# A gather in five groups of fields: the last two groups of a tile hold six and one in place of five and two

## The chip, the cores and the metric

The kernel runs on one core of a Trainium2 chip. The metric is the device time of one execution in microseconds (us). Below, PE is TensorE (PEld its weight loads), DVE is VectorE, ACT is ScalarE, POOL is GpSimd, and SP is the queue that issues plain DMAs.

## The reference

A recommendation model: 26 embedding tables are gathered by id, two layers of field interactions follow (CIN), then a small dense network. All is float32, with a batch of 512 rows.

```python
e = jnp.stack([tbl_0[ids[:, 0]], tbl_1[ids[:, 1]], ..., tbl_25[ids[:, 25]]], axis=1)   # (512, 26, 32)
def _cin_layer(x_prev, x0, W, b):
    return jnp.einsum('bik,bjk,hij->bhk', x_prev, x0, W) + b[None, :, None]
x1 = _cin_layer(e, e, W1, b1)          # W1 (128, 26, 26)
x2 = _cin_layer(x1, e, W2, b2)         # W2 (128, 128, 26)
z = jnp.sum(jnp.concatenate([x1, x2], axis=1), axis=-1)     # (512, 256)
h = jnp.concatenate([z, dense_ctx], axis=1)                 # (512, 272)
h = jnp.maximum(h @ W_top1 + b_top1, 0.0)                   # 512 wide
h = jnp.maximum(h @ W_top2 + b_top2, 0.0)                   # 256 wide
y = h @ W_top3                                              # (512, 1)
```

## The kernel before

**Tiles.** The batch is worked off in four tiles t = 0 to 3 of 128 rows. For each tile, the kernel needs the products of all pairs of fields, summed over the embedding against each third field. Both CIN layers are then weighted sums of these numbers, with weights that are built once, during tile 0.

**Gather.** POOL issues one indirect DMA for each field of each tile, 104 in all, in the order of `GROUPS` (L222). No issue waits for anything but the ids, so POOL runs through them from start to end. A group g holds the fields f0 to f1 − 1, and its semaphore `field_in[t][g]` counts 16 for each of its gathers.

**DVE, `group(t, g)` (L426).** It waits until all fields of the group have landed (L428), transposes them into `eT` with one instruction (L431, 32 elements a field), and then forms, with one instruction a field m, the products of m with other fields (L442) into `pairs`. For a field m below 14 these are the fields up to m; from 14 on they are the fields m to 25, so field m has 26 − m products of 32 elements. Groups from field 14 on are worked off from the highest field down; they come in the order (21, 26), (16, 21), (14, 16) because the products of field m need all higher fields.

**ACT, `spread(t, g)` (L239).** After the transpose of the group (`et_ready`), four copies (L252), one for each quarter of the partitions, lay the fields out on a block diagonal, `e_diag`.

**PE, `turns(t)` (L601).** It waits for all groups of the tile, `pairs_ready` of DVE and `diag_ready` of ACT, and then runs eight turns of matmuls (L588, L596) over `pairs` and `e_diag`. ACT (`save_first`, L260 and L262) and DVE (`save_second`, L538 to L542) empty the banks. Then follow `dense_part`, `z_sums` (L609), `h1_sums` (L637), `h2_sums` (L649) and `y_sums` (L659) of the tile, each with copies of ACT between them (`save_z`, `save_h1`, `save_h2`, `save_y`, L294), and then the turns of the next tile.

**Order by hand.** Each engine's order is that of the code. On DVE, tile 0's groups stand between the sums that build the weights (`two_high`, `two_low` with L479, then L474 and L488), and the groups of tile t + 1 stand behind tile t's `save_second`. In tile 0:

```python
group(0, 2)
two_low(8, A)
group(0, 3)
two_low(3, 8)
group(0, 4)
two_low(0, 3).then_inc(wsym_part, 1)
```

On ACT, `spread(0, 3)` and `spread(0, 4)` stand behind the last copies of F (L320) and weights (L332). In tile 0, ACT also empties the second banks and copies weights (L337, L364), and PE waits for L364 before it transposes the weights (L672). For the tiles 1 to 3, ACT's order is: `spread(t, 0)`, `spread(t, 1)`, `save_z(t-1)`, `save_h1(t-1)`, `spread(t, 2)`, `save_h2(t-1)`, `save_y(t-1)`, `spread(t, 3)`, `spread(t, 4)`, and then the tile's `save_first`.

Of the kernel before, what the change touches and what calls it, by code (L numbers as in the profile page):

```python
# [43 lines left out]
ONES = BBS + NB * NB  # L44
FW = ONES + 1

GROUPS = [(0, 9), (9, 14), (21, 26), (16, 21), (14, 16)]
NG = len(GROUPS)
TURN = 4
TURNS = STEPS // TURN  # L50
# [20 lines left out]
def program(nc, ids, tables, dense, W1, b1, W2, b2, Wt1, bt1, Wt2, bt2, Wt3, y):  # L71
# [3 lines left out]
    with ctx:  # L75
# [136 lines left out]
        def _(pool):  # L212
# [6 lines left out]
            for t in range(TILES):  # L219
                for g, (f0, f1) in enumerate(GROUPS):  # L220
                    for f in range(f0, f1):
# [6 lines left out]
        def _(act):  # L228
# [10 lines left out]
            def spread(t, g):  # L239

                f0, f1 = GROUPS[g]
                act.wait_ge(et_ready, NG * t + g + 1)
# [152 lines left out]
        def _(dve):  # L395
# [30 lines left out]
            def group(t, g):  # L426
                f0, f1 = GROUPS[g]
                dve.wait_ge(field_in[t][g], 16 * (f1 - f0))  # L428
                if t and g == 0:
                    dve.wait_ge(diag_ready, NG * t)  # L430
                nc.vector.transpose(eT[:, :, f0:f1].rearrange("p b f -> p f b"),  # L431
                                    rows[:, t, f0 * EMB:f1 * EMB].rearrange("p (f k) -> p f k", k=EMB)
                                    ).then_inc(et_ready, 1)
                dve.wait_ge(et_ready, NG * t + g + 1)
                if t >= 2 and g == 0:
                    dve.wait_ge(t_done[1], TURNS * (t - 1))
                for m in range(f0, f1) if f0 < A else reversed(range(f0, f1)):
                    if m < A:
                        r, a0, a1 = (AA0 + tri(m) if m < CUT else ROWS0 + tri(m) - tri(CUT)), 0, m + 1
                    else:  # L440
                        r, a0, a1 = bb_row(m), m, FIELDS
                    last = nc.vector.tensor_tensor(  # L442
                        pairs[t % 2][:, :, r:r + a1 - a0], eT[:, :, a0:a1],
                        eT[:, :, m:m + 1].to_broadcast([P, STEPS, a1 - a0]), ALU.mult)
                last.then_inc(pairs_ready, 1)
# [269 lines left out]
```

## Time and profile before

| | |
|---|---|
| time, median of 3 runs (lowest, highest) | 179.32 us (178.56 to 179.96) |
| time of the profiled execution | 177.48 us |
| its span, first to last instruction | 175.7 us |
| PE busy | 141.7 us (81%) |
| POOL busy | 108.7 us (62%), gathers issued from 3.62 to 143.01 us |
| DVE busy | 96.5 us (55%) |
| ACT busy | 92.9 us (53%) |
| mean granted clock of PE | 0.942 |

A timeline row gives the start, the time taken, the engine, the line and the operation. In a tile name, `region` stands for the buffers shared by several tiles: for odd t, `pairs` and `e_diag` lie in `region1` and are printed as `region`. Sizes are partitions x elements. What stands in brackets is how long the engine sat idle before, and what ended that by the profile; several semaphores waited for at one place are put down to one. Busy shares are averages over stages with different limits, so the starts of the tiles are to be read one by one.

### The profile page before, as it was taken

What the parts mean: (1) busy time and instruction counts of PE and PEld (TensorE: products, weight loads), DVE (VectorE), ACT (ScalarE), POOL (GpSimd) and SP (SyncE); (2) the same over time, 40 slices, a digit from 0 to 9 for tenths busy, and PEclk for the clock granted to TensorE, in tenths of its full rate; (3) what the DMA queues carried; (4) which work ended last, traced back from release to release, by engine and by line L of the source; (5) the groups of instructions that cost most, each with busy time, mean ns of one, the idle gap of its engine ahead of it and who ended that gap; (6) DMA issues with size and microseconds to landing.
All of it is one profiled execution on the core that took longest, in us unless ns stands there. A gap on an engine that the chain in (4) does not pass through costs nothing.

```text
span 175.7 us, 3014 instructions
## 1 busy us (share of the span) xinstructions
PE 141.7 (81%) x1089; PEld 123.1 (70%) x1089; DVE 96.5 (55%) x305; ACT 92.9 (53%) x316; POOL 108.7 (62%) x110
## 2 busy tenths in 40 slices
PE   0069999960999398995599999569999946999994
PEld 0066433420999377994599999469999936999993
DVE  5883668639985139880055794505589261553010
ACT  0238999994499647328524463843446384341031
POOL 3777777877797777777777777777777740000000
PEclk9999999996599969999699999969999996999999
DMA  4991010000100110001000110000011000000000
GB/s 117 359 273 22 11 19 11 7 12 13 18 4 11 30 27 17 11 15 15 11 17 15 19 34 11 15 15 11 19 19 34 11 13 4 0 0 13 17 0 2
DMA packets 8109, 5.59 MB, mean 32 GB/s; under 512 B 4477, under 2 KB 7565, under 8 KB 7966
## 3 DMA queue, kind: packets, MB, share of 16 engines
q0 software_dynamic: 3328, 1.71, 6.4%
q1 hardware_dynamic: 2862, 3.31, 5.9%
q10 hardware_dynamic: 1904, 0.38, 1.4%
q8 instruction: 8, 0.13, 0.3%
q14 instruction: 7, 0.06, 0.1%
HBM read 4.93 MB, written 0.00 MB: 28 GB/s over the span
## 4 chain that ended last, share of the span: by engine, by line
POOL 59%; issue 18%; PE 15%; DMA 3%; DVE 2%; POOLq 1%; ACT 1%; ACTq 0%
POOL rows L222 59%; PE p_t L588 5%; PE p_z L609 4%; PE p_t L596 3%; DVE region L442 2%; DMA rows<-in_tbl,idx 1%; DMA idx<-in_ids 1%; POOLq L75 1%; PE p_x L649 1%; PE p_h L637 1%; PE p_z L649 1%; DVE eT L431 0%; PE p_x L609 0%; PE p_x L659 0%; PE p_h L616 0%
## 5 line engine op out<-in xcount | busy, mean ns | idle before, releaser
L222 POOL DMA_INDIRECT rows<-in_tbl,idx x104 | 108.0, 1038 | 33.5 <-issue 31.4
L609 PE MATMUL p_z<-region 124*128 124x128 f32 x256 | 29.5, 276 | 0.2
L260 ACT COPY region<-p_t 124x352 f32<-124x352 f32 x32 | 14.4, 451 | 28.7 <-PE p_t L588 28.6
L609 PEld LDWEIGHTS p_z<-region 124*128 124x128 f32 x256 | 28.9, 192 | 0.7 <-issue 0.7
L588 PE MATMUL p_t<-e_diag,pairs 128*124 128x108 f32 x128 | 19.6, 303 | 8.4 <-ACT e_diag L252 5.5
L538 DVE COPY L<-p_t 74x208 f32<-74x208 f32 x24 | 8.9, 371 | 31.6 <-PE p_t L596 31.6
L588 PEld LDWEIGHTS p_t<-e_diag,pairs 128*124 128x124 f32 x128 | 17.7, 215 | 9.5 <-issue 9.5
L588 PE MATMUL p_t<-region 128*124 128x108 f32 x128 | 19.3, 300 | 6.0 <-issue 3.0
L588 PEld LDWEIGHTS p_t<-region 128*124 128x124 f32 x128 | 17.3, 211 | 6.5 <-issue 3.2
L431 DVE STREAM_TRANSPOSE eT<-rows 128x160 f32<-128x160 f32 (+2 forms) x20 | 9.8, 491 | 15.3 <-DMA rows<-in_tbl,idx 15.1
L442 DVE TENSOR_TENSOR region<-eT 128x32 f32<-128x32 f32 (+13 forms) x52 | 16.9, 393 | 0.3
L442 DVE TENSOR_TENSOR pairs<-eT 128x32 f32<-128x32 f32 (+13 forms) x52 | 16.8, 391 | 0.3
L252 ACT COPY e_diag<-eT 32x160 f32<-32x160 f32 (+2 forms) x40 | 14.3, 357 | 2.1 <-DVE eT L431 1.8
L252 ACT COPY region<-eT 32x160 f32<-32x160 f32 (+2 forms) x40 | 14.3, 357 | 0.4
L580 PE MATMUL p_t<-S,region 128*128 128x509 f32 x28 | 13.4, 594 | 0.4 <-ACT region L320 0.4
L596 PE MATMUL p_t<-e_diag,pairs 128*74 128x72 f32 x128 | 12.1, 242 | 0.0
L596 PE MATMUL p_t<-region 128*74 128x72 f32 x128 | 12.1, 242 | 0.0
L596 PEld LDWEIGHTS p_t<-e_diag,pairs 128*74 128x74 f32 x128 | 11.3, 160 | 0.0
L596 PEld LDWEIGHTS p_t<-region 128*74 128x74 f32 x128 | 11.3, 160 | 0.0
L570 PE MATMUL p_t<-ident,region 128*128 128x128 f32 x16 | 3.0, 349 | 10.2 <-DMA region<-in_L_rec_W 10.2
L270 ACT ACTIVATE z<-p_z,bias_k 128x128 f32<-128x128 f32 x4 | 1.5, 368 | 18.1 <-PE p_z L609 18.1
L580 PEld LDWEIGHTS p_t<-S,region 128*128 128x128 f32 x28 | 5.2, 190 | 6.9 <-issue 4.9
(90 smaller groups left out, 211.2 us busy)
## 6 DMA issues: line engine op xcount, KB each, us to landing
region<-in_L_rec_W SPq DMA_DIRECT2D x1, 1664.0 KB, 8.8
rows<-in_tbl,idx POOLq DMA_INDIRECT x104, 2.4
wt<-in_W_top SPq DMA_DIRECT2D x2, 512.0 KB
w<-in_L_rec_W ACTq DMA_DIRECT2D x1, 338.0 KB, 5.5
gmix<-L SPq DMA_DIRECT2D x4, 56.0 KB
gmix<-L SPq DMA_DIRECT2D x4, 30.0 KB
gmix<-L SPq DMA_DIRECT2D x4, 28.0 KB
idx<-in_ids SPq DMA_DIRECT2D x1, 52.0 KB, 2.6
```

Source lines behind the costliest of these rows:

```text
L222: pool.indirect_dma_start(rows[:, t, f * EMB:(f + 1) * EMB], None, tables[f], bass.IndirectOffsetOnAxis(ap=idx[:, t, f:f + 1], axis=0),).t ...
L252: last = nc.scalar.copy(e_diag[t % 2][part, :, q, slot(f0):slot(f1)], eT[part, :, f0:f1])
L260: nc.scalar.copy(T[0:ROWS0, t % 2, 0:LONG, cols].rearrange("p s (b q) -> p s b q", q=QUADS), sums[0:ROWS0, 0:LONG, :, :])
L431: nc.vector.transpose(eT[:, :, f0:f1].rearrange("p b f -> p f b"), rows[:, t, f0 * EMB:f1 * EMB].rearrange("p (f k) -> p f k", k=EMB)).the ...
L442: last = nc.vector.tensor_tensor(pairs[t % 2][:, :, r:r + a1 - a0], eT[:, :, a0:a1], eT[:, :, m:m + 1].to_broadcast([P, STEPS, a1 - a0]), ...
L538: nc.vector.tensor_copy(L[0:ROWS1, :, cols].rearrange("p s (b q) -> p s b q", q=QUADS), sums[0:ROWS1, A - CUT:SINGLES1, :, :])
L570: last = nc.tensor.transpose(p_w2[i % 4][:, (j - j0) * P:(j - j0 + 1) * P], w2[:, :, j], ident[:, :])
L580: nc.tensor.matmul(p_f[n % 4][:, 0:FW], w2T[:, j, :], S[:, :], start=True, stop=True).then_inc(f_done, 1)
L588: last = nc.tensor.matmul(p_t[0][k % 2][0:ROWS0, b * w:(b + 1) * w].rearrange("p (q j) -> p q j", q=QUADS), pairs[t % 2][:, s, 0:ROWS0], e ...
L596: last = nc.tensor.matmul(p_t[1][k % 2][0:ROWS1, b * w:(b + 1) * w].rearrange("p (q j) -> p q j", q=QUADS), pairs[t % 2][:, s, ROWS0:PAIRS ...
L609: last = nc.tensor.matmul(out, w, x, start=(n == 0), stop=(n == len(terms) - 1))
L649: last = nc.tensor.matmul(h2_sum(c), wt2[:, k, c * P:(c + 1) * P], h1[:, k, :], start=(k == 0), stop=(k == TOP1 // P - 1))
```

## The change

Only the table of groups changes. Field 15 leaves the last group of each tile and joins the one before it, so the last two groups are (15, 21) and (14, 15).

```diff
-GROUPS = [(0, 9), (9, 14), (21, 26), (16, 21), (14, 16)]
+GROUPS = [(0, 9), (9, 14), (21, 26), (15, 21), (14, 15)]
```

POOL issues as many gathers as before. Within the last seven of a tile, the fields were 16, 17, 18, 19, 20, 14, 15 and are now 15, 16, 17, 18, 19, 20, 14.

DVE in tile 0, at `group(0, 3)` between `two_low(8, A)` and `two_low(3, 8)`, before (`eT` and `pairs` as above; L479 is a sum of weights, the last size is the number of fields or columns):

```order
L431 STREAM_TRANSPOSE eT<-rows 128x5x32
L442 TENSOR_TENSOR pairs<-eT 128x32x6
L442 TENSOR_TENSOR pairs<-eT 128x32x7
L442 TENSOR_TENSOR pairs<-eT 128x32x8
L442 TENSOR_TENSOR pairs<-eT 128x32x9
L442 TENSOR_TENSOR pairs<-eT 128x32x10
L479 TENSOR_TENSOR region<-region 128x18x8
```

DVE at the same place of the changed kernel:

```order
L431 STREAM_TRANSPOSE eT<-rows 128x6x32
L442 TENSOR_TENSOR pairs<-eT 128x32x6
L442 TENSOR_TENSOR pairs<-eT 128x32x7
L442 TENSOR_TENSOR pairs<-eT 128x32x8
L442 TENSOR_TENSOR pairs<-eT 128x32x9
L442 TENSOR_TENSOR pairs<-eT 128x32x10
L442 TENSOR_TENSOR pairs<-eT 128x32x11
L479 TENSOR_TENSOR region<-region 128x18x8
```

The transpose takes six fields, and the product of field 15 (11 fields wide) stands ahead of the five L479 sums.

DVE in tile 0, some rows later, at `group(0, 4)`, as a difference of the two kernels:

```order
 L479 TENSOR_TENSOR region<-region 128x22x4
-L431 STREAM_TRANSPOSE eT<-rows 128x2x32
-L442 TENSOR_TENSOR pairs<-eT 128x32x11
+L431 STREAM_TRANSPOSE eT<-rows 128x32
 L442 TENSOR_TENSOR pairs<-eT 128x32x12
 L479 TENSOR_TENSOR region<-region 128x23x3
```

The last transpose takes one field and has one product behind it. In the tiles 1 to 3 the two groups change in the same way, with nothing between them.

ACT in tiles 1 to 3, here tile 2, around `spread(2, 3)` and `spread(2, 4)` (`x4` are the four copies of one call):

```order
 L289 ACTIVATE region<-p_z,bias 128x128
 L294 COPY yrow<-p_x 1x128
-L252 COPY e_diag<-eT 32x32x5 x4
-L252 COPY e_diag<-eT 32x32x2 x4
+L252 COPY e_diag<-eT 32x32x6 x4
+L252 COPY e_diag<-eT 32x32 x4
 L260 COPY region<-p_t 124x22x16
```

The same eight copies stand at the same place, four of them a field wider and four a field narrower. PE, POOL and SP have the same rows as before.

## Rows read from the trace of the kernel before

**Rows 1.** the page, part 4: shares of the span in the last chain, by line
```profile
POOL rows L222 59%; PE p_t L588 5%; PE p_z L609 4%; PE p_t L596 3%; DVE region L442 2%; DMA rows<-in_tbl,idx 1%; DMA idx<-in_ids 1%; POOLq L75 1%; PE p_x L649 1%; PE p_h L637 1%; PE p_z L649 1%; DVE eT L431 0%; PE p_x L609 0%; PE p_x L659 0%; PE p_h L616 0%
```

**Rows 2.** timeline at tile 3's start: start us, us, engine, line, op, tiles, count
```profile
142.22 0.48 DVE L431 STREAM_TRANSPOSE eT<-rows 128x160 f32<-128x160 f32 x1 [5.03 <-DMA rows<-in_tbl,idx]
143.45 0.26 ACT L294 COPY yrow<-p_x 1x128 f32<-1x128 f32 x1 [0.69 <-PE p_x L659]
143.61 2.68 ACT L252 COPY region<-eT 32x160 f32<-32x160 f32 x8
144.74 1.00 DVE L442 TENSOR_TENSOR region<-eT 128x352 f32<-128x352 f32 x2
146.39 1.89 PE L588 MATMUL p_t<-region 128*124 128x108 f32 x8 [2.98 <-DVE region L442]
```

**Rows 3.** timeline at the start of tile 2's turns, ACT and PE
```profile
113.02 2.67 ACT L252 COPY e_diag<-eT 32x160 f32<-32x160 f32 x8
115.79 1.96 PE L588 MATMUL p_t<-e_diag,pairs 128*124 128x108 f32 x8 [2.97 <-issue]
```

**Rows 4.** timeline of DVE, ACT and PE ahead of tile 0's turns
```profile
38.16 0.48 DVE L431 STREAM_TRANSPOSE eT<-rows 128x160 f32<-128x160 f32 x1 [4.75 <-DMA rows<-in_tbl,idx]
38.68 1.77 DVE L442 TENSOR_TENSOR pairs<-eT 128x192 f32<-128x192 f32 x5
40.37 1.56 DVE L479 TENSOR_TENSOR region<-region 128x144 f32<-128x144 f32 x5
41.85 0.29 DVE L431 STREAM_TRANSPOSE eT<-rows 128x64 f32<-128x64 f32 x1
42.17 1.24 ACT L252 COPY e_diag<-eT 32x64 f32<-32x64 f32 x4 [1.76 <-DVE eT L431]
43.56 1.96 PE L588 MATMUL p_t<-e_diag,pairs 128*124 128x108 f32 x8 [5.46 <-ACT e_diag L252]
```

**Rows 5.** timeline of POOL: gathers 24 and 25, in tile 3 gathers 102 and 103
```profile
35.80 0.94 POOL L222 DMA_INDIRECT rows<-in_tbl,idx  x1 [0.30 <-issue]
37.05 0.95 POOL L222 DMA_INDIRECT rows<-in_tbl,idx  x1 [0.30 <-issue]
...
139.56 0.94 POOL L222 DMA_INDIRECT rows<-in_tbl,idx  x1 [0.30 <-issue]
140.81 0.95 POOL L222 DMA_INDIRECT rows<-in_tbl,idx  x1 [0.30 <-issue]
```

**Rows 6.** by line and shape: count | busy us, mean ns of one | idle before
```profile
L431 DVE STREAM_TRANSPOSE eT<-rows 128x160 f32<-128x160 f32 x12 | 5.8, 480 | 13.4 <-DMA rows<-in_tbl,idx 13.4
L252 ACT COPY e_diag<-eT 32x160 f32<-32x160 f32 x24 | 8.3, 344 | 0.2
L252 ACT COPY e_diag<-eT 32x288 f32<-32x288 f32 x8 | 3.6, 449 | 0.1
L252 ACT COPY e_diag<-eT 32x64 f32<-32x64 f32 x8 | 2.4, 301 | 1.9 <-DVE eT L431 1.8
L442 DVE TENSOR_TENSOR pairs<-eT 128x352 f32<-128x352 f32 x4 | 2.1, 523 | 0.1
L431 DVE STREAM_TRANSPOSE eT<-rows 128x64 f32<-128x64 f32 x4 | 1.2, 294 | 0.3 <-DMA rows<-in_tbl,idx 0.2
```

**Rows 7.** timeline of PE behind tile 0's turns
```profile
59.61 0.62 PE L672 MATMUL p_w<-ident,region 128*124 128x128 f32 x4 [2.59 <-ACT region L364]
```

**Rows 8.** windows: length, busy us (x) of PE, PEld, DVE, ACT, POOL; PEclk, DMA, GB/s
```profile
43.50:48.30 4.80, 4.74 (x32) 4.77 (x33) 4.77 (x32) 2.12 (x10) 3.58 (x5) 0.59 0.10 16
113.00:115.80 2.80, 0.01 (x1) 0.04 (x1) 0.00 (x0) 2.60 (x9) 2.19 (x3) 0.99 0.08 17
115.80:118.90 3.10, 3.10 (x18) 3.10 (x19) 0.04 (x1) 0.57 (x2) 2.26 (x3) 0.50 0.09 11
118.90:128.80 9.90, 9.90 (x112) 9.90 (x112) 6.01 (x21) 3.71 (x13) 7.57 (x8) 0.99 0.08 15
```

**Rows 9.** timeline of POOL: a long gather issue in tile 1
```profile
47.77 3.91 POOL L222 DMA_INDIRECT rows<-in_tbl,idx  x1 [0.31 <-issue]
```

## The prediction

> **What bounds the kernel now.** I read the profile in this order: the chain that ended last, then the timeline where the turns of a tile start, then the waits of DVE for gathers, then the grouped rows for prices.
>
> The chain by line puts 59% of the span on the gather issues of POOL [rows 1]. Read alone, this says that the last gather sets the end. The timeline shows something else. At the start of tile 3's turns [rows 2], DVE had finished the last products at 144.74 + 1.00 = 145.74, but PE began at 146.39. What ended just before that is ACT: its eight diagonal copies (`spread` of the last two groups) ran from 143.61 to 146.29, 0.10 us before PE. They followed without a gap on `save_y` of tile 2 (143.45), which waited for PE. So tile 3 starts when ACT has come through `save_y` and 2.68 us of copies, and the gathers were just in time. Tile 2 is the same: copies 113.02 to 115.69, PE at 115.79 [rows 3]. Hence tiles 1 to 3 are a ring of PE and ACT, from one tile's turns over its sums and `save_y` to the next one's turns, 30.60 us from tile 2 to tile 3. Whatever delays the ring's entry in tile 0 is carried to the end.
>
> The entry does hang on a gather [rows 4]. In tile 0, DVE sat idle 4.75 us until 38.16, when field 20 had landed, the last of the group (16, 21) and the 24th gather, issued at 35.80 [rows 5]. From there everything is serial on DVE: transpose, five products, five weight sums (L479), the transpose of (14, 16) at 41.85. ACT's four copies waited for it (idle 1.76 before 42.17) and ended at 43.41, and PE, idle for 5.46 us, started at 43.56. Afterwards ACT is the busier one in tile 0's turns and PE waits 2.59 us for its L364 copies before it can transpose the weights, at 59.61 [rows 7], so nothing there takes up a late start.
>
> **The change part by part.** The number of gathers, products, transposes and bytes stays. Field 15 moves from the last group to the one before.
>
> - *Tile 0, the wait.* The group that DVE waits for now has six fields, so it is complete with the 25th gather, not the 24th. Their issues stand at 35.80 and 37.05: **+1.25 us**. From issue to landing it was 2.36 us here (38.16 − 35.80); I take the same. The gather of field 14, one issue (1.25 us) later, lands near 40.7, long before DVE asks.
> - *Tile 0, DVE's transposes.* 160 elements take 480 ns and 64 take 294 [rows 6], that is 1.94 ns an element, so 192 take about 542 and 32 about 232: **+0.06** before the products, **−0.06** at the last transpose.
> - *Tile 0, one product moved ahead.* The product of field 15 (352 elements, 523 ns [rows 6]) now stands ahead of the weight sums and the last transpose. Products overlap: two, of 352 and 384, end 1.00 us after the first starts [rows 2], and the second takes about 0.55, so the first costs **+0.45 us**. The last transpose starts at 41.85 + 1.25 + 0.06 + 0.45 = 43.61.
> - *Tile 0, ACT.* The six-field copies run while DVE multiplies, and are hidden. The last four copies shrink from 64 to 32 elements. From 160 to 288 elements a copy grows by (449 − 344)/128 = 0.82 ns an element, from 64 to 160 by 0.45 [rows 6]; so four copies save 0.06 to 0.10: **−0.08**.
> - Sum for tile 0: 1.25 + 0.06 + 0.45 − 0.06 − 0.08 = **+1.62 us**; PE would start near 45.2. DVE's weight sums behind it end about 1.2 us later, but PE asks for them only at 59.61, where it waits for ACT [rows 7].
> - *Tiles 1 to 3 in the ring.* There ACT runs all eight copies back to back on the path. Four grow by 32 elements (+0.10 at 0.82 ns), four shrink by 32 (−0.06 to −0.10): 0 to **+0.04 us** a tile, 0.1 over three.
> - *Tile 3's gathers.* Its six-field group waits for the gather issued at 140.81, not 139.56 [rows 5]. At the 2.66 us that it took from 139.56 to 142.22 [rows 2], DVE starts at 143.47 and has it transposed at 144.0. ACT, itself 1.7 late, comes to it at 145.3: hidden by 1.3 us. Then six products (the five took 1.77, plus 0.45) end at 146.2, and the last transpose at about 146.45; ACT wants that at 145.3 + 1.5 = 146.8. Hidden, but by **0.35 us only**. That is the new thin place. If the ring were not late, it would be the path: 146.45 + 1.15 for four copies + 0.10 = 147.7 against 146.39, +1.3 us.
>
> Sum: 1.62 + 0.1 = **+1.7 us**. The profiled execution took 177.48 us (span 175.7 and 1.8 outside it): 179.2. The median of the runs shown, 179.32, is 1.84 above that execution, and one of them is as high as 179.96. The late start doesn't depend on this difference, so I forecast 179.32 + 1.7 = **181.0 us** (+0.95%). Bounds of the main term: nothing less than the wait alone, +1.25, if the moved product hid behind something; at most 1.25 + 0.35 if landing takes the 2.66 us of tile 3, with 0.45 and 0.1 more, +2.1. So 180.5 to 181.4 before the scatter of runs, which is 0.7 either side.
>
> **Rivals.**
>
> *A. The chain of waits is right, and the delay of tile 0 is lost somewhere.* Then only the last tile's gathers matter, +1.3 us: 180.6 (+0.7%). For it: 59% of the chain is POOL [rows 1]. Against it: the gap from 145.74 to 146.39 at DVE's end, and ACT ending 0.1 before PE in both tiles [rows 2, 3].
>
> *B. One more blocked gather issue.* An issue usually takes 0.95 us, but the one at 47.77 took 3.91 while DVE ran its weight sums, 2.96 too many [rows 9]. One more before the end takes the 0.35 us of slack of tile 3 and then shows: 1.7 + 2.6 = +4.3, 183.6. Against it: in tile 0 DVE's weight sums move by about 1.2 us and the gathers stand 1.25 us apart, so the next one should meet the sums in the same phase, with the same end. The Trainium skill (SBUF — State Buffer, Who interferes with whom) holds that a VectorE instruction with two SBUF inputs shuts out a GpSimd one that reads SBUF, until one of them ends; the long issue under DVE's two-input sums agrees in kind. By that rule the block should last one DVE instruction; the row lasts 3.91 us, so it can't size the risk here.
>
> *C. PE's clock.* Each tile's turns begin at the lower level: 18 matmuls took 3.10 us at a granted clock of 0.50 (1.2 GHz) from 115.80, against 112 in 9.90 us at 0.99 afterwards [rows 8]. At the later rate the 18 take 1.59, so a low start costs 1.5 us a tile. In tile 2 the clock had stayed high through the idle time (0.99 from 113.00 to 115.80) and fell just as the turns began. If, in the later position, all three tiles 1 to 3 kept the high level, 4.5 us come back: 181.0 − 4.5 = **176.5**, faster than before. It decides for "faster by over 1%" once at least 3.5 us are saved, so in all three tiles, not two. Against it: the idle time of 3 us ahead of these turns stays as it is. The other way round, a low stretch as long as tile 0's (0.59 over the 4.80 us from 43.50, so 0.41/0.50 of them, 3.9 us [rows 8]) in place of 3.1 adds about half the difference, 0.42 us a tile: 182.3. The Trainium skill (TensorE: Matmul & The Clock Gate, HAM oscillation) states that idle gaps in a loop bring TensorE back to half rate each time; this change lengthens tile 0's gap, and there the clock was low already.
>
> **How the numbers follow.** Forecast (180.5 to 181.4): 0.50. A: 0.17. B: 0.08. C faster: 0.05; C slower: 0.12. Something less, such as gathers landing sooner in tile 0 or a thinner effect than half: 0.08. The range from 179.4 to 182.8 takes in the forecast, A and C slower with the runs' scatter, and leaves out B, C faster and the lower half of the rest (0.17 in all). A measurement of this kernel can tell about 1% from no change, and 1% is 1.8 us, so my +1.7 lies just inside. Slower by over 1% is B, C slower, and somewhat under half of the forecast (0.08 + 0.12 + 0.23 = 0.43); faster 0.05; within 1% the rest, 0.52. So no change that can be told is a little likelier than slower, but the sign I expect is plus.
>
> **What would show it.** In the changed profile: DVE's idle time before tile 0's six-field transpose near 6.0 us, starting near 39.4; PE's first turn near 45.2 in place of 43.56; ACT's eight copies still back to back behind `save_y` in tiles 1 to 3, and tile 3's turns near 148.1 (right), or with a gap in front of the last four copies (the gathers bind, A or B). Wrong would be a first turn within 0.5 us of the old one, or tiles 1 to 3 further apart than 30.6 us by more than 0.3 with ACT waiting for DVE.

## The result, and the profile after

The changed kernel took 180.14 us in the median of 17 runs (178.58 to 181.15), the kernel before 179.35 (176.38 to 181.32). The ratio is 1.0105 with a 95% interval from 1.006 to 1.015, that is 1.1 to 2.7 us slower. It counts of each kernel only the runs within 1.5% of its fastest, which leaves out ten of the 17 runs of before (those over 179.03 us) and none of the changed kernel's, so it is larger than the difference of the medians, 0.8 us, and of the means of all runs, 180.00 − 179.32 = 0.7 us. All of these have the same sign, but the size is less certain than the interval looks. Forecast were +1.7 us and 181.0 us. The profiled execution took 178.91 us, 1.43 more than that of before.

The page of the changed kernel, the clock in 40 slices (its span is 177.1 us):

```profile
PEclk9999999995589999999969999987999998799999
```

The timeline of DVE, ACT and PE ahead of tile 0's turns answers to [rows 4]:

```profile
39.88 0.54 DVE L431 STREAM_TRANSPOSE eT<-rows 128x192 f32<-128x192 f32 x1 [4.76 <-DMA rows<-in_tbl,idx]
40.45 2.20 DVE L442 TENSOR_TENSOR pairs<-eT 128x192 f32<-128x192 f32 x6
44.09 0.24 DVE L431 STREAM_TRANSPOSE eT<-rows 128x32 f32<-128x32 f32 x1
...
44.36 1.03 ACT L252 COPY e_diag<-eT 32x32 f32<-32x32 f32 x4 [2.35 <-DVE eT L431]
...
45.54 1.96 PE L588 MATMUL p_t<-e_diag,pairs 128*124 128x108 f32 x8 [7.87 <-ACT e_diag L252]
```

The six-field transpose starts at 39.88, not at 38.16, and the turns at 45.54, not at 43.56. The stretch on DVE from the one transpose to the other is 44.09 − 39.88 = 4.21 us, before it was 3.69. POOL (the 23rd and the 25th gather) says why the wait itself grew by 1.7 and not by 1.25:

```profile
33.59 2.36 POOL L222 DMA_INDIRECT rows<-in_tbl,idx  x1 [0.31 <-issue]
...
37.50 0.94 POOL L222 DMA_INDIRECT rows<-in_tbl,idx  x1 [0.30 <-issue]
```

The 25th gather was issued at 37.50 against 37.05 before [rows 5]: executions differ in which gathers take POOL 2 to 4 us to issue (here the 23rd, with 2.36 us) and for how long, and here that made 0.45 us. It does not belong to the change: a kernel below with the same tile 0 issued its 25th gather at 36.97. Here it landed 2.38 us after its issue.

At tile 3's turns (to be held against [rows 2]), ACT's copies still follow `save_y` without a gap, and PE starts 0.10 us behind them, 1.43 us later than before. The last transpose of DVE is done at 145.12, and ACT asks for it four copies later, near 146.6:

```profile
144.89 0.23 DVE L431 STREAM_TRANSPOSE eT<-rows 128x32 f32<-128x32 f32 x1
...
144.96 0.26 ACT L294 COPY yrow<-p_x 1x128 f32<-1x128 f32 x1 [0.69 <-PE p_x L659]
145.12 2.60 ACT L252 COPY region<-eT 32x192 f32<-32x192 f32 x8
...
147.82 1.09 PE L588 MATMUL p_t<-region 128*124 128x108 f32 x8 [2.90 <-issue]
```

The starts of the turns are 45.54, 86.73, 117.27 and 147.82, against 43.56, 85.31, 115.79 and 146.39: later by 1.98, 1.42, 1.48 and 1.43 us. So 0.56 us of tile 0's delay were lost on the way to tile 1, and nothing after. Three windows of the changed kernel (columns as in [rows 8]) show PE's clock in those places:

```profile
60.50:68.50 8.00, 5.96 (x42) 4.28 (x43) 3.12 (x5) 4.18 (x12) 5.94 (x7) 1.00 0.17 29
86.70:92.00 5.30, 5.27 (x39) 5.30 (x40) 1.50 (x6) 1.14 (x4) 4.08 (x5) 0.68 0.10 16
88.10:91.20 3.10, 3.10 (x21) 3.10 (x21) 0.86 (x3) 0.89 (x4) 2.47 (x3) 0.50 0.11 19
```

From 60.50 to 68.50, where PE transposes the weights, the clock stayed high here; in the kernel before the same window had 0.79. From 86.70 to 92.00 it had 0.68 (before, 0.84): it began high, was at the low level (0.50) from 88.10 to 91.20, and high again from 91.50. The 0.56 us are a sum of three parts. Tile 0's turns lost 0.45 us, since their low stretch was longer (from their start to the weights' transposes it took 62.04 − 45.54 = 16.50 us, before 16.05), the transposes up to the first of L609 gained 0.94 (8.53 us for 9.47), and the rest of the way to tile 1 gained 0.07.

### The profile page after: what moved, and what is told of

Its sections match the earlier page's. It is cut to its first block, busy times and chain, and to the rows that moved or that the text cites. A ratio compares the mean times of both kernels' runs of the same rounds, so it can differ in the third digit from the quotient of the medians.

```text
span 177.1 us, 3014 instructions
## 1 busy us (share of the span) xinstructions
PE 141.4 (80%) x1089; PEld 122.4 (69%) x1089; DVE 96.3 (54%) x305; ACT 92.8 (52%) x316; POOL 107.7 (61%) x110
## 4 chain that ended last, share of the span: by engine, by line
POOL 59%; issue 19%; PE 15%; DMA 3%; DVE 2%; POOLq 1%; ACT 1%; ACTq 0%
POOL rows L222 59%; PE p_t L588 5%; PE p_z L609 4%; PE p_t L596 3%; DVE region L442 2%; DMA idx<-in_ids 1%; DMA rows<-in_tbl,idx 1%; POOLq L75 1%; PE p_x L649 1%; PE p_h L637 1%; PE p_z L649 1%; DVE eT L431 0%; PE p_x L609 0%; PE p_x L659 0%; PE p_h L616 0%
## 5 line engine op out<-in xcount | busy, mean ns | idle before, releaser
L609 PE MATMUL p_z<-region 124*128 124x128 f32 x256 | 29.5, 276 | 0.2
L609 PEld LDWEIGHTS p_z<-region 124*128 124x128 f32 x256 | 28.9, 192 | 0.7 <-issue 0.7
L431 DVE STREAM_TRANSPOSE eT<-rows 128x160 f32<-128x160 f32 (+3 forms) x20 | 9.8, 492 | 14.4 <-DMA rows<-in_tbl,idx 14.3
L442 DVE TENSOR_TENSOR region<-eT 128x32 f32<-128x32 f32 (+13 forms) x52 | 16.9, 392 | 0.3
L442 DVE TENSOR_TENSOR pairs<-eT 128x32 f32<-128x32 f32 (+13 forms) x52 | 16.8, 391 | 0.3
L252 ACT COPY e_diag<-eT 32x160 f32<-32x160 f32 (+3 forms) x40 | 14.1, 353 | 4.5 <-DVE eT L431 4.1
L252 ACT COPY region<-eT 32x160 f32<-32x160 f32 (+3 forms) x40 | 14.1, 353 | 0.4
```

Of the source, the lines that this page charges most:

```text
L252: last = nc.scalar.copy(e_diag[t % 2][part, :, q, slot(f0):slot(f1)], eT[part, :, f0:f1])
L442: last = nc.vector.tensor_tensor(pairs[t % 2][:, :, r:r + a1 - a0], eT[:, :, a0:a1], eT[:, :, m:m + 1].to_broadcast([P, STEPS, a1 - a0]), ...
L609: last = nc.tensor.matmul(out, w, x, start=(n == 0), stop=(n == len(terms) - 1))
```

## The experiments

Ratios are to the kernel before, run beside each, and are taken as in the section above. The next two columns use every run. "All runs" is the difference of the means in us. "Like clock" takes each run less the mean of the kernel before's runs at the same mean granted clock (79 runs at four levels, given in the last section), and then the mean: it leaves out what a kernel gains or loses by how often its clock is low. The scatter of the runs makes it uncertain by 0.2 to 0.5 us either way. "Turns 0" and "turns 3" are the starts of tile 0's and tile 3's turns in the one profiled execution.

| kernel | ratio | 95% interval | all runs | like clock | turns 0 | turns 3 |
|---|---|---|---|---|---|---|
| before | 1 | | | | 43.56 | 146.39 |
| changed | 1.0105 | 1.006 to 1.015 | +0.7 | +0.7 | 45.54 | 147.82 |
| new groups in tile 0 alone | 1.0156 | 1.010 to 1.021 | +2.0 | +1.1 | 45.05 | 149.90 |
| new groups in tiles 1 to 3 alone | 1.0105 | 1.002 to 1.019 | +1.5 | +1.0 | 43.78 | 148.55 |
| wait of one issue more | 1.0149 | 1.009 to 1.021 | +2.0 | +1.0 | 45.19 | 150.31 |
| wait of two issues more | 1.0085 | 1.004 to 1.013 | +1.7 | +1.2 | 45.37 | 148.36 |
| before, early entry | 1.0013 | 0.997 to 1.006 | −0.3 | −0.9 | 42.72 | 147.60 |
| early entry, two gathers fewer | 0.9912 | 0.987 to 0.996 | −1.3 | −1.0 | 42.59 | 146.44 |
| changed, early entry | 1.0000 | 0.996 to 1.004 | +0.1 | +0.1 | 43.73 | 148.47 |
| before, memsets | 0.9873 | 0.983 to 0.992 | −2.1 | −1.6 | 42.55 | 147.39 |
| memsets, wait of one more | 0.9946 | 0.990 to 0.999 | −1.0 | −0.8 | 43.28 | 145.62 |
| memsets, wait of two more | 1.0041 | 1.000 to 1.008 | 0.0 | +0.3 | 44.64 | 147.47 |
| changed, memsets | 0.9940 | 0.990 to 0.999 | −0.8 | −0.7 | 42.64 | 146.31 |
| memsets, early entry | 0.9906 | 0.987 to 0.995 | −1.6 | −1.8 | 42.13 | 146.11 |

At like clock the times go by the start of tile 0's turns, except where tile 3's gathers come in (the new groups in tiles 1 to 3 alone). The five kernels whose turns 0 came 1.0 us or more later than the 43.56 of before are 0.3 to 1.2 us slower, the six with earlier ones are 0.7 to 1.8 us faster, and the one that was put back is within 0.1 us.

**Each half of the change alone.** One table for each tile; in the first kernel the new one holds for t = 0, in the second for t > 0.

```diff
+SIX_ONE = [(0, 9), (9, 14), (21, 26), (15, 21), (14, 15)]
+def groups(t):
+    return SIX_ONE if t == 0 else GROUPS
```

> The groups (15, 21) and (14, 15) in tile 0 alone; tiles 1 to 3 keep (16, 21) and (14, 16). Theory (late entry into the ring of PE and ACT): tile 0's turns start about 1.6 to 2.0 us later than the 43.56 us of before, the start of every later tile is as late as in the changed kernel, and the time is that of the changed kernel, ratio to before 1.008 to 1.011. Rival (the gathers of the last tile set the end): tile 0's delay is lost, the ratio is 1.000 within 0.3%, and tile 3's turns start near 146.4.

> The reverse: tile 0 keeps (16, 21) and (14, 16), tiles 1 to 3 have the new groups. Theory: tiles 1 and 2 start their turns when they did (85.3 and 115.8, within 0.2), since ACT comes to the copies after the transposes there, but in tile 3 the six-field group is complete one gather later and becomes the path: turns near 147.6 in place of 146.39, time +1.2 us, ratio 1.006. So the two halves of the change (1.6 and 1.2) would not add up, together they gave 1.4 to 1.9. Rival (ACT's wider copies on the ring cost something in each tile): each of tiles 1, 2 and 3 starts later than the one before by a further 0.2 us or more. Rival (the last tile hides it all): ratio 1.000.

With tile 0 alone, PE's turns start as follows:

```profile
45.05 1.96 PE L594 MATMUL p_t<-e_diag,pairs 128*124 128x108 f32 x8 [6.80 <-ACT e_diag L258]
86.53 1.96 PE L594 MATMUL p_t<-region 128*124 128x108 f32 x8 [2.97 <-issue]
118.52 1.96 PE L594 MATMUL p_t<-e_diag,pairs 128*124 128x108 f32 x8 [2.97 <-issue]
149.90 1.10 PE L594 MATMUL p_t<-region 128*124 128x108 f32 x8 [2.97 <-issue]
```

Tile 0 is later by 1.49 us and tile 1 by 1.22, somewhat under the 1.6 to 2.0 expected. Then tile 1 took 31.99 us to tile 2, where it took 30.48 before, and that is the clock: the window over its turns has 0.57 (in the kernel before 0.82 over the same window).

```profile
85.50:93.50 8.00, 6.97 (x44) 7.00 (x45) 1.73 (x6) 2.03 (x9) 6.17 (x7) 0.57 0.09 15
```

Kernels with tile 0's old groups have such a tile too (the early entry below, 31.99 us again). But all 12 runs of this kernel and of the one with the wait of one issue more had a mean clock of 0.933 or less, against 39 of 79 of the kernel before, so whether a late entry makes the long low stretch likelier stays open, and part of the +1.6% may be that. At like clock tile 0's half costs 1.1 us: the last tile, which had its old groups, did not swallow the delay. In the other half, tile 2's turns start at 115.89, within 0.1 us of before. Tile 3's start hangs on DVE and the gathers:

```profile
144.46 0.54 DVE L437 STREAM_TRANSPOSE eT<-rows 128x192 f32<-128x192 f32 x1 [6.36 <-DMA rows<-in_tbl,idx]
147.16 0.23 DVE L437 STREAM_TRANSPOSE eT<-rows 128x32 f32<-128x32 f32 x1
...
147.42 1.03 ACT L258 COPY region<-eT 32x32 f32<-32x32 f32 x4 [0.83 <-DVE eT L437]
...
148.55 1.96 PE L594 MATMUL p_t<-region 128*124 128x108 f32 x8 [5.01 <-DVE region L448]
```

ACT waited 1.20 us for the six-field transpose and 0.83 us for the last one, and PE began at 148.55, 2.2 us later than before; 1.2 were forecast. The rest is that POOL's gathers of tile 3 were issued 1.2 us later than before in this execution, with one long issue that took 1.15 us over the usual 0.94:

```profile
131.79 2.09 POOL L228 DMA_INDIRECT rows<-in_tbl,idx  x1 [0.30 <-issue]
```

So the gathers of tile 3 can bind when the ring is not late, as I had worked out. How often they do is not settled: the interval is wide (6 runs), and a kernel further down with the same groups in tiles 1 to 3 shows no cost. The times alone do not tell the two halves apart (+1.1 and +1.0 us at like clock); the early entry further down does.

**The wait alone.** DVE's order and the groups are those of before; only the issue order of tile 0 differs, so that the five-field group is complete one issue later.

```diff
-                for g, (f0, f1) in enumerate(GROUPS):
-                    for f in range(f0, f1):
+                order = [(g, f) for g, (f0, f1) in enumerate(GROUPS) for f in range(f0, f1)]
+                if t == 0:
+                    order = order[:-7] + [(4, 15)] + order[-7:-2] + [(4, 14)]
```

> DVE's and ACT's order is that of before in all tiles; in tile 0 alone the gather of field 15 is issued ahead of those of 16 to 20 and still counts for the last group, so that the five-field group is complete with the 25th gather. Theory: this is the wait without the moved product: DVE's five-field transpose and tile 0's turns start 1.25 us later, time +1.2 us, ratio 1.007; what the changed kernel has above it (about 0.4 us in tile 0) is the product of field 15. Rival (the moved product and the wider instructions cost the most, the wait is covered by other work): under 0.5 us, ratio below 1.003.

```profile
39.79 0.48 DVE L434 STREAM_TRANSPOSE eT<-rows 128x160 f32<-128x160 f32 x1 [5.98 <-DMA rows<-in_tbl,idx]
...
45.19 1.96 PE L591 MATMUL p_t<-e_diag,pairs 128*124 128x108 f32 x8 [6.58 <-ACT e_diag L255]
```

The turns of tile 0 start 1.63 us later, of which 0.39 is that the 25th gather itself was issued later (37.44 against 37.05). Its time can't be told from that of the kernel with tile 0's whole half (1.0156). Counted from the issue of the 25th gather, the turns come 7.75 us later here (45.19 − 37.44) and 8.08 there (45.05 − 36.97), which gives 0.33 us for the moved product and what goes with it. So the wait is the main part, and the moved product a small one.

**Twice the wait.** As above, with both gathers of the last group ahead: `[(4, 15), (4, 14)] + order[-7:-2]`.

> The kernel before with both gathers of the last group issued ahead of fields 16 to 20 in tile 0, so that the five-field group is complete with the 26th gather, two issues later than before. Theory (the wait goes one for one into the entry and to the end): transpose near 40.7 to 41.0, tile 0's turns near 46.0 to 46.4 (2.5 us later than 43.56), time 2.5 us over before and about 1.2 over the kernel with the wait of one issue, ratio 1.014 to 1.018. Rival (what the wait of one issue cost, 2.7 us by its ratio, was mostly the clock's low stretches and not the wait): the same as that kernel within 0.3 us.

```profile
31.91 1.77 POOL L225 DMA_INDIRECT rows<-in_tbl,idx  x1 [0.30 <-issue]
...
39.97 0.48 DVE L434 STREAM_TRANSPOSE eT<-rows 128x160 f32<-128x160 f32 x1 [6.16 <-DMA rows<-in_tbl,idx]
...
45.37 1.96 PE L591 MATMUL p_t<-e_diag,pairs 128*124 128x108 f32 x8 [6.51 <-ACT e_diag L255]
```

The expectation was missed: the turns start at 45.37, and the time is +0.85%, not above that of one issue. The 22nd gather took 1.77 us where it took 2.96 before, so the 26th was issued at 37.72 and not at 38.30, and blocked issues hid 0.6 us of the longer wait in this trace. Against the kernel with the wait of one issue they hid 1.0 us: there the gather waited for was issued at 37.44, so the second issue cost 0.28 us and not 1.25, and the turns are only 0.18 us later (at like clock, the time 0.2 us). So blocked issues had to be dealt with first.

**Early entry.** Tile 0's last group goes ahead of the five weight sums, in the kernel before and, as another kernel, in the changed one.

```diff
             group(0, 3)
-            two_low(3, 8)
             group(0, 4)
+            two_low(3, 8)
             two_low(0, 3).then_inc(wsym_part, 1)
```

> The kernel before with one edit of DVE's order in tile 0: the last group (14, 16) stands ahead of the five weight sums that stood between the last two groups. Theory of a ring with the gathers just behind it: its transpose starts when the 26th gather has landed, near 40.7 in place of 41.85, so tile 0's turns start about 1.2 us earlier, tiles 1 and 2 as well; but tile 3's turns hang on its gathers (last transpose 144.42) and gain no more than 0.3 to 0.4 us: the same delay costs in full and the same advance does not pay, ratio 0.997 to 1.000. Rival (a ring alone, gathers have slack): all tiles and the end 1.2 us earlier, ratio 0.993.

```profile
41.00 0.30 DVE L431 STREAM_TRANSPOSE eT<-rows 128x64 f32<-128x64 f32 x1 [0.16 <-DMA rows<-in_tbl,idx]
145.62 0.30 DVE L431 STREAM_TRANSPOSE eT<-rows 128x64 f32<-128x64 f32 x1 [0.18 <-DMA rows<-in_tbl,idx]
...
42.72 1.96 PE L588 MATMUL p_t<-e_diag,pairs 128*124 128x108 f32 x8 [3.96 <-ACT e_diag L252]
147.60 1.10 PE L588 MATMUL p_t<-region 128*124 128x108 f32 x8 [2.98 <-DVE region L442]
```

The last transpose starts at 41.00, right when the 26th gather lands, and the turns 0.84 us earlier than before. The ratio stays where it was (1.0013), but at like clock the kernel is 0.9 us faster: eight of its twelve runs had a mean clock of 0.933 or less, and that hides the gain. My reason for the unchanged ratio was also wrong in this execution: ACT's copies ran without a gap up to PE's start in tile 3, the transpose begun at 145.62 was done 0.3 us before ACT wanted it, and the early start was lost between tiles 1 and 2, which were 31.99 us apart, again in a long stretch at the low clock. The next kernel was to ask the same by time.

> The early entry of the last kernel, and POOL relieved of two of its 104 gathers: fields 14 and 15 of tile 1 are filled by plain loads of the first 128 rows of their tables (so tile 1's result is not the reference's; the work of all other engines is the same). Theory (with an early entry, tile 3 hangs on POOL's last gather, not on the ring): the last gather is issued 2.5 us earlier, and now tile 3's turns, too, keep the 1.2 us of the early entry, so that time falls by 1.2 us against before, ratio 0.993 (0.988 to 0.997). Rival (the ring alone sets tile 3, and the early entry simply gets lost in the clock's low stretches): no difference to the early-entry kernel, ratio 0.999 to 1.001.

```diff
+                        if t == 1 and g == 4:
+                            continue
...
+            for f in (14, 15):
+                sp.dma_start(rows[:, 1, f * EMB:(f + 1) * EMB], tables[f][0:P, :]).then_inc(field_in[1][4], 16)
```

```profile
143.66 2.68 ACT L257 COPY region<-eT 32x160 f32<-32x160 f32 x8
...
146.44 1.09 PE L593 MATMUL p_t<-region 128*124 128x108 f32 x8 [2.98 <-issue]
```

Its ratio, 0.9912, lies 1.0% under that of early entry alone, with intervals that don't meet. But the two ratios stand against different sets of runs of the kernel before, and at like clock the two kernels are 1.0 and 0.9 us faster than before, which can't be told apart. The trace agrees with that: here, too, ACT's copies are back to back, and this execution was spared the long low stretch. So it is not shown that POOL's pace limits what an early entry gives.

> The changed kernel (six and one in all tiles) with the last group of tile 0 ahead of the five weight sums. Theory (the wait for the 25th gather stays, the sums between come off the path): the six-field transpose of tile 0 starts near 39.4 to 39.9, the one-field one right behind its products near 42.2 to 42.5, tile 0's turns near 43.7 to 44.0, as before the change within 0.3. Then tile 3's six-field group binds, turns 1.2 us later than before's 146.39 plus what POOL is late, ratio to before 1.005 to 1.010. Rival (the late entry is all there is, tile 3's gathers have slack): ratio 1.000.

```profile
43.73 1.96 PE L588 MATMUL p_t<-e_diag,pairs 128*124 128x108 f32 x8 [6.08 <-ACT e_diag L252]
```

In the changed kernel, the same edit puts tile 0's turns back to 43.73 (tile 3's start at 148.47, behind a long stretch at the low clock as above), and the time back to that of before: 1.0000, and +0.1 us at like clock where the changed kernel has +0.7. This is the plainest proof of the entry: everything else of the change is in this kernel. It is also a miss, since I expected tile 3's gathers to cost 0.5 to 1%. They were issued by 140.55 here, 1.5 us sooner than before.

**The blocked issues.** A memset of one column on DVE, each to a column of its own, ahead of each product (L442) and of each call that issues the weight sums of L479, L474 and L488 (one or two sums a call).

```diff
+            def gap():
+                n = next(breaks)
+                nc.vector.memset(pause[:, n:n + 1], 0.0)
...
                 for m in range(f0, f1) if f0 < A else reversed(range(f0, f1)):
+                    gap()
```

> The kernel before with one more tiny instruction on DVE, a memset of one column, ahead of each product and each weight sum (about 110 in all, 0.06 to 0.1 us each). Question: why single gather issues take 3 to 4 us. Theory (POOL's issue is shut out as long as DVE runs two-input instructions without a gap): no issue over 1.5 us is left, the 24th gather is issued 1.5 to 2 us earlier (near 34 instead of 35.80), the last one 4 to 5 us earlier; the entry of tile 0 then comes about 1 us earlier (2 less the memsets on the path), ratio 0.993 to 1.000. Rival (the long issues are POOL's or the DMA rings' own): they stay at 3 to 4 us, and the memsets cost 0.7 us in tile 0, ratio 1.003 or more.

The groups of POOL's gathers and of the memsets, by line:

```profile
L224 POOL DMA_INDIRECT rows<-in_tbl,idx x104 | 102.7, 988 | 33.5 <-issue 31.4 <-DMA idx<-in_ids 2.1
L430 DVE MEMSET pause<- 128x1 f32 x154 | 9.1, 59 | 0.0
```

154 memsets of 59 ns came on top of DVE's work, and a gather issue fell from 1038 to 988 ns in the mean, 5.3 us over 104 of them; the last one was issued at 136.51, not at 142.07. In tile 0:

```profile
28.13 2.27 POOL L224 DMA_INDIRECT rows<-in_tbl,idx  x1 [0.30 <-issue]
...
34.62 0.95 POOL L224 DMA_INDIRECT rows<-in_tbl,idx  x1 [0.31 <-issue]
...
36.87 0.48 DVE L437 STREAM_TRANSPOSE eT<-rows 128x160 f32<-128x160 f32 x1 [3.01 <-DMA rows<-in_tbl,idx]
...
39.73 2.68 ACT L254 COPY e_diag<-eT 32x160 f32<-32x160 f32 x8
...
42.55 1.96 PE L598 MATMUL p_t<-e_diag,pairs 128*124 128x108 f32 x8 [3.73 <-ACT e_diag L254]
```

The 24th gather is issued 1.2 us sooner and the turns start 1.0 us sooner. The time falls by 1.3% (by 1.6 us at like clock). In this kernel the entry no longer hangs on the gather: ACT comes to its eight copies only at 39.73, behind its copies of F and the weights, and runs them without a gap up to PE's start. The only issue over 1.5 us that is left, at 28.13, ran beside the weight sums of L458 and L463 (L465 and L470 here), which had no memsets. The other four kernels with memsets have at most the same one (1.72 to 2.26 us), and nothing else over 1.33 us.

In the kernel before, the long issue of [rows 9], from 47.77, ended at 51.68, 0.84 us after the train of DVE's 18 sums below. But not every train holds an issue up: the one at 43.83 ran beside 23 sums and took 0.95 us.

```profile
43.83 0.95 POOL L222 DMA_INDIRECT rows<-in_tbl,idx  x1 [0.30 <-issue]
...
43.58 3.23 DVE L474 TENSOR_TENSOR region<-region 128x168 f32<-128x168 f32 x23
46.73 4.11 DVE L488 TENSOR_TENSOR region<-region 128x25 f32<-128x25 f32 x18
```

So a gather issue can be held up while DVE runs two-input instructions without a gap, and with a memset between them, which reads nothing, it got through. Which issues are caught is not explained. The Trainium skill (SBUF — State Buffer, Who interferes with whom) has a two-input VectorE instruction contend with a GpSimd instruction that reads SBUF, and a block last for one instruction; it also reports, as inferred, that `tensor_tensor` does not hold up the issuing of DMAs by GpSimd. The memsets' effect on the issues speaks against the last point, and the 3.91 us of [rows 9] show that here a block lasted over a train of instructions.

**The change and the waits again, with memsets.**

> The changed kernel (six and one) with the memsets, to be compared with the kernel of before with the memsets (tile 0's turns at 42.55, ratio 0.987). Theory: the late entry does not depend on blocked issues, so tile 0's turns start 1.6 to 1.9 us later, near 44.2 to 44.5 (the wait 1.25, the product 0.45, and the memset ahead of it 0.07), and the ratio is 0.995 to 0.999. Rival (the change costs time because it moves DVE's products against POOL's issues and gets more of them blocked): ratio within 0.3% of 0.987.

```profile
34.61 0.94 POOL L224 DMA_INDIRECT rows<-in_tbl,idx  x1 [0.30 <-issue]
...
36.91 0.55 DVE L437 STREAM_TRANSPOSE eT<-rows 128x192 f32<-128x192 f32 x1 [3.06 <-DMA rows<-in_tbl,idx]
...
42.64 1.96 PE L598 MATMUL p_t<-e_diag,pairs 128*124 128x108 f32 x8 [3.90 <-ACT e_diag L254]
```

> The kernel with the wait of one issue more (field 15 issued ahead of 16 to 20 in tile 0, DVE's order as before), with the memsets. Theory, with the blocked issues gone: the five-field transpose 1.25 us after the 36.87 of the kernel with memsets alone, tile 0's turns near 43.8, ratio 0.994. Rival (the wait does not go one for one into the end): ratio 0.989 or less.

```profile
35.47 0.94 POOL L227 DMA_INDIRECT rows<-in_tbl,idx  x1 [0.30 <-issue]
...
37.73 0.48 DVE L440 STREAM_TRANSPOSE eT<-rows 128x160 f32<-128x160 f32 x1 [4.27 <-DMA rows<-in_tbl,idx]
...
43.28 1.96 PE L601 MATMUL p_t<-e_diag,pairs 128*124 128x108 f32 x8 [5.15 <-ACT e_diag L257]
```

> The kernel with the wait of two issues more, with the memsets. Without them its time had come out at +0.85% where 2.5 us were expected, in an execution in which POOL's gathers 22 to 24 had been blocked 1.2 us less. Theory: that was the scatter of the blocked issues; with them gone the five-field transpose starts 2.5 us after 36.87, tile 0's turns near 45.0 to 45.1, ratio 1.000 to 1.002, 1.25 us over the one-issue kernel. Rival (a second issue of waiting is hidden by something): as the one-issue kernel within 0.4 us.

```profile
36.83 0.94 POOL L227 DMA_INDIRECT rows<-in_tbl,idx  x1 [0.30 <-issue]
...
39.16 0.48 DVE L440 STREAM_TRANSPOSE eT<-rows 128x160 f32<-128x160 f32 x1 [5.59 <-DMA rows<-in_tbl,idx]
...
44.64 1.96 PE L601 MATMUL p_t<-e_diag,pairs 128*124 128x108 f32 x8 [6.07 <-ACT e_diag L257]
```

DVE starts 2.25 to 2.33 us after the issue of the gather that it waits for, the 24th, 25th and 26th, in every one of them. The times step up with the wait: 0.9873, 0.9946, 1.0041, so +0.7% and +0.95% for one issue each, 1.3 and 1.7 us where 1.25 were forecast (at like clock 0.8 and 1.1 us). The changed kernel stands at 0.9940, 0.7% or 1.2 us over before with memsets (0.9 us at like clock). These steps have intervals of about 0.6% either way. In its one trace nothing of this is seen: its turns in tile 0 start no later than 42.64, because in its profiled execution no gather of tile 0 was blocked at all and the 25th was issued at 34.61, 1.26 us sooner than with memsets alone (35.87); against the issue they come at 8.03 us. With memsets alone they come at 7.93, but that is ACT's doing (39.73 above); where the gather still sets the entry, in the two kernels with a longer wait, they come at 7.81. That leaves 0.22 us for the moved product and the narrower copies, where I had 0.37, and 0.13 of the difference is the narrower copies (see below).

> Both edits that helped: the memsets between DVE's two-input instructions, and tile 0's last group ahead of the five weight sums. Theory (the entry sets the ring, and the gathers are now early enough not to bind in tile 3): tile 0's turns start 0.5 to 1.5 us earlier than the 42.55 of the kernel with the memsets alone (bounded by the 26th gather, issued near 37.1, landing near 39.5), tile 3's turns follow by the same amount, ratio to before 0.978 to 0.985. Rival (nothing more to gain behind the memsets): ratio 0.987 as before.

```profile
39.29 2.70 ACT L254 COPY e_diag<-eT 32x160 f32<-32x160 f32 x8
...
42.13 1.96 PE L598 MATMUL p_t<-e_diag,pairs 128*124 128x108 f32 x8 [3.75 <-ACT e_diag L254]
```

Both edits together start tile 0's turns at 42.13, 0.4 us sooner than memsets alone where 0.5 to 1.5 were expected. The last transpose of DVE was done by 39.52, and what PE waited for were ACT's eight copies, again without a gap from 39.29. The time, 0.9906, is no better than with the memsets alone (0.9873, 7 runs); the two can't be told apart (nor at like clock, −1.8 and −1.6 us), and both are faster than before and than the changed kernel. The memsets alone, the smaller edit, are the version to keep.

## Why the prediction was right

**The ring and its entry: right.** The change costs what the later entry costs. It is there with tile 0's half alone, and gone when tile 0's turns start on time. The size is less sure than the mechanism: +1.7 us was forecast, and measured were +1.9 by the ratio, +1.4 in the pair of traces, and +0.7 by the means of all runs and at like clock. The median, 180.14 us, lies below the 180.5 to 181.4 of the sum, but inside the range given with the runs' scatter (179.4 to 182.8). The chain of waits by line, with POOL at 59%, did not tell this, and the changed kernel's chain has the same 59%.

**The wait, +1.25: right in kind, mis-sized in any one trace.** From the transposes' starts it was 39.88 − 38.16 = 1.72, of which 0.45 came from POOL's blocked issues and 0.02 from landing (2.38 for 2.36).

**The moved product, +0.45 and +0.06 for the transpose: right.** DVE's stretch grew by 0.52 us in this pair of traces.

**ACT's copies: mis-sized.** I gave −0.08 to the last four of tile 0. They took 1.03 us, for 1.24 before: −0.21. By shape:

```profile
L252 ACT COPY e_diag<-eT 32x192 f32<-32x192 f32 x8 | 3.0, 379 | 1.8 <-DVE eT L431 1.8
L252 ACT COPY e_diag<-eT 32x32 f32<-32x32 f32 x8 | 2.0, 249 | 2.4 <-DVE eT L431 2.4
```

A copy of 32 elements takes 249 ns and one of 192 takes 379. From 64 to 32 elements it fell by 52 ns, not by 14 to 26. Therefore ACT's eight copies in tiles 1 to 3 take 2.60 us, 0.07 less than before, where I had +0.04. The ring as a whole did not move by that: from tile 1's turns to tile 3's it took 61.09 us, before 61.08. The 0.1 us that I added for it is not there.

**Tile 3's gathers: hidden, as said,** but not by the 0.35 us worked out. The last transpose was done 1.5 us before ACT asked for it: POOL had issued its last gather at 141.08, 1.0 us sooner than before. With that scatter, the slack I worked out was no more than a middle.

**The rivals.** A is out: its +1.3 us would need tile 0's delay to be lost. B did not happen as one more blocked issue, but its mechanism is real: without the blocked issues the kernel is 1.3% faster by the ratio and 0.9% at like clock. C took another form. In tiles 1 to 3 the turns began at the high level, as C wanted (8 matmuls in 1.09 us, not 1.96), but the clock fell 1.2 to 1.6 us later, and the low stretch then was at least as long as before (at 0.50 from 88.10 to 91.20, before from 85.31 to 88.30): the fifth turn of tile 1 began 7.35 us after the first, before 7.22, so nothing came back there. What did come back were 0.94 us at the weights' transposes and 0.07 behind them. Less the 0.45 us that tile 0's turns had lost, with a longer low stretch as the slower form of C has it, these are the 0.56 us. Tile 0's delay is 1.72 (wait) + 0.52 (DVE's stretch) − 0.05 (the narrower transpose before ACT's start) − 0.21 (ACT) = 1.98 us; less 0.56 this leaves the 1.4 us of the span. So the forecast sum of +1.7 is near the 1.4 of the traces in part by luck: tile 0's term (1.62 for 1.98) was too small by what POOL was late, and against that stands a gain of 0.56 us in the clock that the sum did not have.

## What to carry to other kernels

When two chains run nearly abreast, look at the start of each stage for the engine that ended last, not at the largest share of the chain; a delay at the entry of a ring goes through every lap. A group's size decides after which transfer its first work can start, and what work is put ahead of its last part. And where VectorE runs long trains of two-input instructions beside GpSimd's gathers, a tiny one-operand instruction between them can pay.

## What the runs showed of the hardware that I had not expected

PE's clock explains most of the scatter between runs of one kernel. Over the three groups of the kernel before with a clock for each run, those with a mean granted clock of 0.95 and over took 177.5 us in the mean (16 runs), those with 0.94 to 0.943 took 178.6 (24 runs), those with 0.932 to 0.933 took 179.5 (13 runs), and those with 0.923 to 0.924 took 179.6 (26 runs). The changed kernel's took 179.17 at 0.941 to 0.942 (5 runs), 180.05 at 0.933 (8) and 180.95 at 0.924 (4), so 0.6, 0.5 and 1.3 us more at like clock. None of its 17 runs had 0.95; whether that is the change's doing or chance is open. One longer stretch at 1.2 GHz in one tile, as from 85.50 to 93.50 above, makes 1.5 us of this.

A gather issue on POOL took 0.94 us when undisturbed, and up to 4.90 us beside DVE's weight sums; with a 59 ns memset between DVE's instructions no issue beside them took over 1.33 us. Left open are which issues are caught, how often tile 3's gathers bind, and what sets the instant at which the clock falls after an idle stretch.
